# Moving the reload of constant tables to the end of each image's convolution, behind the last store

### Which function is being tuned?

```
x = x + L0(gn(x))   # three gates over (C,H), (C,W), (H,W): zpool, 7x7 conv, sigmoid; mixed by softmax weights
x = x + L1(gn(x))   # 3x3 conv, 256 -> 256, weights mixed from block-circulant projections
x = x + L2(gn(x))   # w = sigmoid(W2 relu(W1 mean(dwt_ll(x)))); x * w
x = x + L3(gn(x))   # 8x8 windows shifted by 4, 8 heads, softmax attention
...
def _gn(v, G=32, eps=1e-5): m, s = mean and var over a group; return (v - m) / sqrt(s + eps)
```

### What was edited?

The wait for `v_lo` and the four table transfers leave the step "conv20.0" and stand in the step "convend", between the store of the last unit of X and the fetch of the same unit for the next image. Everything else is the same.

```diff
@@ -654,13 +654,12 @@
                                 store_x2(n // COMPS - 1)
                             if n > COMPS and n % COMPS == 5 and img + 1 < NB:
                                 fetch(n // COMPS - 1)
-                        if f == "conv20.0" and img + 1 < NB:
-                            sp.wait_ge(v_lo, at(v_lo, CT * 2 * COMPS))
-                            bands_to_chip(l0c_in)
-                            sp.dma_start(ind, c_ind).then_inc(l0c_in, 16)
                         if f == "convend":
                             store_x2(UNITS - 1)
                             if img + 1 < NB:
+                                sp.wait_ge(v_lo, at(v_lo, CT * 2 * COMPS))
+                                bands_to_chip(l0c_in)
+                                sp.dma_start(ind, c_ind).then_inc(l0c_in, 16)
                                 fetch(UNITS - 1)
                         yield f
```

### What did one profiled run look like?

How to read it: one execution, slowest core, us unless ns; L and a number is a source line. 1 busy time by engine, 2 the same in 40 slices (tenths; PEclk the granted TensorE clock), 3 DMA queues, 4 the chain that set the end, 5 groups by cost and what they waited for, 6 DMA issues and landing times.

```text
span 2959.0 us, 68446 instructions
## 1 busy us (share of the span) xinstructions
PE 2369.5 (80%) x27236; PEld 1319.3 (45%) x27236; DVE 2293.1 (77%) x4555; ACT 1707.6 (58%) x4440; POOL 1383.2 (47%) x1052
## 2 busy tenths in 40 slices
PE   0157728899698978899798978898898979898776
PEld 0132315544454545444454545444544545454443
DVE  6868675878787887878887887888887888886443
ACT  0231118655766558654875567654876567655776
POOL 4304471365724574455634573356534572364222
PEclk9977859999899989999899989999999989999998
DMA  5400040004110240005100330005010421011101
GB/s 157 118 3 10 34 149 16 30 30 150 60 37 23 80 143 30 30 30 167 49 31 23 116 107 31 30 30 186 31 44 21 139 72 45 23 51 58 44 30 37
DMA packets 91347, 184.51 MB, mean 62 GB/s; under 512 B 37510, under 2 KB 50454, under 8 KB 80406
## 3 DMA queue, kind: packets, MB, share of 16 engines
q1 hardware_dynamic: 88854, 177.78, 18.5%
q10 hardware_dynamic: 2176, 2.36, 0.3%
HBM read 107.23 MB, written 72.86 MB: 61 GB/s over the span
## 4 chain that ended last, share of the span: by engine, by line
PE 52%; DVE 22%; ACT 11%; issue 7%; POOL 5%; ACTq 1%; SPq 0%; DMA 0%; DVEq 0%; POOLq 0%
PE F L1950 21%; PE QP L2006 6%; PE QP L2022 4%; PE QP L2013 4%; PE SP L2038 3%; PE O L2066 2%; ACT xs L1129 2%; PE PTR L2048 2%; PE F L1828 2%; PE F L1852 1%; ACT g_raw L1011 1%; DVE Z L1630 1%; DVE xs L1748 1%; ACT tmp L968 1%; ACTq L927 1%
## 5 line engine op out<-in xcount | busy, mean ns | idle before, releaser
L1950 PE MATMUL F<-g_raw,cw_hi 128*128 128x512 f16 x2304 | 701.6, 387 | 35.9 <-ACT tmp L1000 23.3
L856 POOL TENSOR_TENSOR xs<-xs,rec 128x512 f32<-128x512 f32 x256 | 283.2, 1107 | 754.2 <-DVE rec L1740 752.3
L1129 ACT ACTIVATE xs<-xs,mx 128x64 f32<-128x64 f32 x2048 | 511.3, 336 | 89.0 <-DVE mx L1735 88.9
L1950 PE MATMUL F<-g_raw,cw_lo 128*128 128x512 f16 x1152 | 443.9, 385 | 0.0
L1950 PEld LDWEIGHTS F<-g_raw,cw_hi 128*128 128x128 f16 x2304 | 220.8, 99 | 293.9 <-ACT tmp L1000 26.9
L1724 DVE TENSOR_TENSOR xs<-SP,bias 128x512 f32<-128x512 f32 (+2 forms) x384 | 181.6, 500 | 112.4 <-PE SP L2038 111.2
L841 POOL TENSOR_TENSOR tmp<-X,uw 128x512 f32<-128x512 f32 x128 | 175.6, 1384 | 186.2 <-DVE X L1587 172.2
L2006 PE MATMUL QP<-tok_hi,qkv_hi 128*128 128x512 f16 x512 | 199.1, 389 | 75.8 <-ACT qq L1114 24.1
L1739 DVE TENSOR_REDUCE sums<-xs 128x8 f32<-128x512 f32 x256 | 173.5, 678 | 94.9 <-ACT xs L1129 93.9
L1852 PE MATMUL F<-ident,g_raw 128*128 128x128 f32 x512 | 102.7, 318 | 156.1 <-ACT tmp L968 143.4
L1327 DVE SCALAR_TENSOR_TENSOR g_raw<-l0c,gn,g_raw 128x512 f16<-128x512 f32 x192 | 177.1, 967 | 52.2 <-ACT g_raw L990 36.3
(11 more groups left out here) (288 smaller groups left out, 5652.1 us busy)
## 6 DMA issues: line engine op xcount, KB each, us to landing
X<-in_x SPq DMA_DIRECT2D x32, 1024.0 KB, 6.2
scratch_x<-X SPq DMA_DIRECT2D x32, 1024.0 KB, 5.2
xs<-scratch_x SPq DMA_DIRECT2D x56, 512.0 KB, 3.6
out_x<-xs SPq DMA_DIRECT2D x56, 512.0 KB, 2.7
l0c<-scratch_t SPq DMA_DIRECT2D x8, 1876.0 KB, 10.5
l0c<-in_c_ind SPq DMA_DIRECT2D x8, 1024.0 KB, 6.3
l0c<-scratch_t SPq DMA_DIRECT2D x8, 640.0 KB, 12.7
l0c<-scratch_t SPq DMA_DIRECT2D x8, 576.0 KB, 13.2
```

What stands on the lines that cost most here:

```text
L856: G.tensor_tensor(keyed(sc[:, u % 4, :]), keyed(sc[:, u % 4, :]), rec[:, u % 4, :].unsqueeze(2).to_broadcast([P, 8, TOK]), ALU.mult).then_ ...
L1129: last = S.activation(keys, keys, ACT.Exp, bias=mx[:, u % 4, i:i + 1])
L1950: last = T.matmul(F[:, n % 2, :], wgt[:, ci, C3 * comp + dx, P * co:P * co + P], win[which], start=(ci == 0 and dx == 0 and j == 0), stop= ...
```

### What were the times without the change?

| | |
|---|---|
| median of 3 runs | 2960.92 us (2959.52 to 2961.15) |
| the profiled execution, its own time / its span | 2961.15 us / 2959.0 us |
| granted TensorE clock, mean | 0.937 |
| busy: PE, DVE, ACT, POOL | 80%, 77%, 58%, 47% |
| chain that ended last | PE 52%, DVE 22%, ACT 11%, issue 7%, POOL 5%, DMA 0% |
| share of 16 DMA engines, queue q1 | 18.5% |
| tables in `l0c`, KB per image | 1876 + 640 + 576 from `scratch_t`, 1024 of `ind` |
| PE's first read of a table in the third of the eight images (L1865) | 1146.4 us |

### What was expected?

The prediction took the refetch of X's last quarter, late behind the tables, to bound each seam: 7 x 8 = 56 us, 48 after allowances for the first seam and engines winning back, hence 3009 us, range 2978 to 3035.

### Did it help?

Slower: a run takes 1.5% more time than it did.

With the change the kernel takes 3003.22 us, median of four runs (2999.62 to 3003.81), against 2960.22 us (2959.25 to 2961.15) before: a ratio of 1.0149, 95% interval 1.0129 to 1.0169, or 43.0 us. Fourteen executions of the changed kernel are on record, from 2993.80 to 3014.24 us. The one that was profiled took 3012.02 us with a span of 3010.1 us, so all that its trace adds up to is to be held against 51.1 us (3010.1 - 2959.0) and not against 43.0.

A forecast was written before the change was run, and what follows sets the result against it.

The forecast's parts named there:

- What bounds the seam: Between two images, the next image's statistics and normalisation wait for the refetch of X's last quarter, with some 2.5 us of slack.
- How late the refetch comes: At the seam, the last refetch drains behind the tables, landing at about 1089 instead of 1078.6; VectorE stalls about 8 us.
- Nothing to be won in the old place: In the tables' old place the queue idled between 1048 and 1063 us, so moving them away wins nothing.
- The first seam: One of seven seams at 8 us; the loss may be less here, as the tables already stood close to the seam.
- The sum of 48 us: Seven seams at 8 us make 56 us; a smaller first seam and engines off the chain bring it to 48 us.
- strongest other side: Transfers of the convolution's end run undisturbed and the tables' burst overlaps only waits that exist anyway: 2955 us.

### Why was the prediction right, and what it mis-sized?

**What bounds the seam: right.** The prediction held that at a seam between two images the end is set by the refetch of the last quarter of X, on which the statistics and so the normalisation of the next image hang, with some 2.5 us of slack. The profile after shows this wait as new: VectorE stood 7.36 us for X at the seam near 1090 us, PE's next wait grew by 7.45 us, and the six seams from the second on add 44.9 us. With the tables in their old place and nothing but a delay of 12.3 us ahead of the refetch, the kernel took 3032.3 us, 71.5 us more than before, and VectorE waited for X 62.1 us more.

**How late the refetch comes: right, by a slightly different route.** Forecast was a landing about 25 us after the last store, where it had been 14.6 (8.41 to the issue and 6.2, the median, to the landing), and a stall of 8 us. Measured were 24.3 us (1092.88 - 1068.56) and 7.5 us on average (44.9 / 6). The prediction let the refetch be issued early and drain behind the tables. In fact SyncE was held until 14.66 us after the store, 11.09 us of it at the issue of the third table, `t_1d`, and then the refetch took 9.66 us to land. With `t_hw`, whose pieces are of 256 bytes, back in its old place and the other three tables (3.4 MB) ahead of the refetch, SyncE was not held, and the kernel took 2981.8 us, still 21 us more than before: VectorE could start 12.1 us after the refetch's issue, where a landing had taken 6.2.

This is how the Trainium skill, "DMA: Bandwidth & Descriptors", section "Queues, rings and completion order", describes it: on each DMA engine the descriptors are consumed in the order of the ring. The trace agrees, with those 12.1 us. The Trainium skill, "Perfetto Trace Analysis", section "DMA Instruction — HWDGE (DVE, Sync)", says that the profiled window of such an instruction covers the wait for the unit that makes the descriptors and their making, and not the moving of the data; the trace agrees here too, as the refetch shows 0.38 us of issuing and 9.66 us to landing.

**Nothing to be won in the old place: right from the second seam on.** The prediction held that the tables cost nothing where they stood, as the queue idled there. From an image's first store of X to its last the kernel took 86.30 us before (977.63 to 1063.93) and 86.30 us after (982.26 to 1068.56). Its reason was read a little too early: it has the tables on chip at 1048 us, but the last of them was only issued at 1047.70 and takes 6.3 us to land, so the queue had nothing left to move from about 1054 us on.

**The first seam: sized in the wrong sense.** The prediction counted seven seams at 8 us, with less for the first perhaps, and took 48 of 56 us. The first seam lost nothing: before the change the tables stood there ahead of another refetch, which GpSimd and VectorE waited 3.6 and 2.8 us for; with the change these waits are gone. From the first image's first store to the second's the kernel took 353.8 us before and 353.1 after.

**The sum of 48 us: near, and in part by luck.** It took 8 us off for the first seam and for what the engines win back together. Leaving out the first seam alone uses up these 8. In the trace, the four seams from the second to the fifth made VectorE wait 29.2 us, but the four stretches around them, from one image's first store to the next one's, became longer by 5.0, 5.8, 6.0 and 6.5 us, 23.3 in all. About a fifth was won back, and nothing in the sum is left for that. At the other end stands a loss that the prediction doesn't have, in stretches where TensorE's granted clock was lower. The clearest is behind the last image's first store, where no refetch is left to wait for. The rows give length, busy time of PE, PEld, DVE, ACT and POOL with counts, granted clock, DMA share and GB/s, of before and then of after:

```profile
2617.39:2959.00 341.61, 268.85 (x3882) 154.37 (x3879) 185.37 (x391) 227.83 (x587) 116.91 (x100) 0.94 0.14 48
```

```profile
2662.99:3010.10 347.11, 274.35 (x3882) 156.92 (x3879) 184.94 (x391) 227.65 (x587) 116.82 (x100) 0.92 0.14 47
```

The same 3882 matmuls kept PE busy 5.5 us longer, and the stretch is 5.5 us longer. The two stretches ahead of it, with the last two seams, became longer by 12.3 and 10.4 us, with waits of 9.3 and 6.4. So the 51.1 us of the profiled execution are 23.3 us of four seams, 22.7 of the last two and 5.5 of the end, less 0.4 up to the second image. The sum of the six waits, 44.9 us, is near the 43.0 us between the medians, but it comes from an execution that lost 51.1. How the 43.0 divide is not on record; if all six seams cost what the four did, 5.8 us each, they make 35 us, an estimate. That the other 8 go with the clock is not shown; in its favour, the shortest execution, of 2993.8 us, had a mean clock of 0.934, and the longest, of 3014.2 us, one of 0.926.

**The main cause, and the rivals.** The loss comes from the wait for the refetch of the last quarter of X, behind 4.1 MB of tables that are first read some 80 us after the last store (1146.4 against 1063.93 in the kernel before): VectorE waited 44.9 us more for X, at six seams, in the profiled execution. It is not the burst as such: the same four transfers put behind the refetch and the first row of attention, still inside the seam, gave 2954.7 us, not slower than before. The forecast's strongest other side, that the burst overlaps only waits that exist anyway, would have given 2955 us; it is false of the changed place, and the burst in that later place came to 2954.7. Nor is the refetch the only transfer that is needed at once: with the tables behind it but ahead of the load of a row of `scratch_x` for the attention, VectorE's new wait vanished and the kernel still took 3004.4 us, since ScalarE now waited 43.7 us for the row.

**What stays open.** With the burst behind the first row of attention the kernel was 6.1 us faster than before, of which about 2.5 us are the first seam's and 2.7 the next image's. The profiled execution after the change was 9 us longer than its median; in it the stretch from 1984.84 to 2325.08, from one image's first store to the next, took 340.2 us, the one before it 334.1 us. Its wait for X was longer (9.3 us against 7.6), and TensorE's granted clock was lower in a part of it, as these rows show, both from 129 us behind the image's first store on:

```profile
1780.00:1842.00 62.00, 51.39 (x813) 35.28 (x815) 49.18 (x92) 52.90 (x158) 38.49 (x32) 0.97 0.09 28
```

```profile
2114.00:2176.00 62.00, 51.75 (x781) 34.52 (x779) 49.16 (x90) 53.37 (x156) 38.29 (x32) 0.91 0.10 30
```

In the second, 781 matmuls are counted in the time of 813, at a mean clock of 0.91 instead of 0.97. Why the clock differed there, and whether the longer stand at the seams lowers it further on, is not shown by anything that was run. Nor was it tried apart how much of `t_hw`'s half of the loss is SyncE being held and how much is its data ahead of the refetch.

### What carries over to other kernels?

In a queue that one engine issues in a fixed order, a transfer costs nothing by its size alone; it costs what it delays behind it, beyond that one's slack. Before placing a bulk reload, find at the place the transfers behind it, when each is first read, and how much slack it has. Look for a gap in the issues with no transfer after it that is needed soon, and put data that are read late behind all that are read soon. With one such transfer out of the way the next can become the one that is waited for, so a repair has to be checked against every consumer at the seam.

### What did the runs show of the hardware?

Five transfers of 64 bytes between DRAM tensors, each waited for, took 12.3 us from the first issue to the next transfer's, some 2.5 us each. The issue of `t_1d` (576 KB), right behind that of `t_hw` (640 KB in pieces of 256 bytes), held SyncE 7.10 to 12.72 us, over the seams of all the kernels that have them in this order; with `t_hw` elsewhere, behind the 1876 KB of the first table, the same issue took 0.45 to 0.96 us. So the holding that goes with the many small pieces was seen at the issue behind them (11.09 us at the seam shown), not at their own (0.92 us).
